# Products with v of an attention kernel issued for eight key tiles at once, with eleven rooms for transposed probabilities

### Which function is being tuned?

```python
def _L0_gnn_ref(x, spatial_encoding, edge_encoding, Wq, Wk, Wv, Wo):
    ...
    q = split_heads(x @ Wq.T)
    k = split_heads(x @ Wk.T)
    v = split_heads(x @ Wv.T)
    bias = (spatial_encoding + edge_encoding)[:, None]
    a = jnp.einsum('bhnd,bhmd->bhnm', q, k) * scale + bias
    row_nonzero = jnp.any(a != 0, axis=-1, keepdims=True)
    a = jnp.where(row_nonzero, a, -jnp.inf)
    p = jax.nn.softmax(a, axis=-1)
    p = jnp.where(jnp.isnan(p), 0.0, p)
    o = jnp.einsum('bhnm,bhmd->bhnd', p, v)
    o = o.transpose(0, 2, 1, 3).reshape(B, N, D)
    return o @ Wo.T
h = jnp.maximum(_layernorm(x, axis=-1), 0.0)
x = x + _L0_gnn_ref(h, adj, adj, L0_gnn_Wq, L0_gnn_Wk, L0_gnn_Wv, L0_gnn_Wo)
```

### What was edited?

The products with v of all eight key tiles of a query tile are issued together, in every eighth tick, where two key tiles were issued in every second tick. `probsT` has eleven rooms, where it had four; the copy into a room waits for the products of the block that was in that room before. The number of matmuls, transposes and copies stays. The launch asks for a smaller DMA scratch area.

```diff
--- before.py
+++ after.py
@@ -24,25 +24,12 @@
 BIG = 3.0e38
...
 T_LAG = 10
 PV_LAG = 12
+PV_TILES = 8
+ROOMS = 11
 DVE_BLOCKS = (1, 3, 7)
 TAIL = PV_LAG + 5
...
@@ -157,7 +144,7 @@
         v_sb = sb("v_sb", [P, 2, T, P])
         adj_sb = sb("adj_sb", [P, T, N])
         probs = sb("probs", [P, 2, J, N])
-        probsT = sb("probsT", [P, 4, J * P])
+        probsT = sb("probsT", [P, ROOMS, J * P])
         neg_max = sb("neg_max", [P, 2, T * J])
         row_sum = sb("row_sum", [P, 2, T * J])
         keep = sb("keep", [P, 16])
@@ -227,6 +214,18 @@
 
         block = ctx.enter_context(nc.Block())
 
+        def room(i):
+
+            return i % BSLOTS % ROOMS
+
+        def before_in_room(i):
+
+            n = i % BSLOTS
+            last = n - 1
+            while last % BSLOTS % ROOMS != n % ROOMS:
+                last -= 1
+            return i - n + last
+
         def wait(eng, s, value):
 
             if not isinstance(value, int) or value > 0:
@@ -496,7 +495,7 @@
                                                probs[:, t % 2, j, mi * P:(mi + 1) * P], ident[:, :])
                 last.then_inc(block_done, 1)
 
-            def products(tile, half_index, gi, t, mi):
+            def products(tile, tile_i, half_index, gi, t, mi):
 
                 brought(pe, tile, mi)
                 if mi == 0 and t % 4 == 0:
@@ -504,7 +503,7 @@
                 for j in range(J):
                     last = nc.tensor.matmul(o_acc[j * HD:(j + 1) * HD, (t % 4) * P:(t % 4 + 1) * P],
                                             v_sb[:, gi % 2, mi, j * HD:(j + 1) * HD],
-                                            probsT[:, mi % 4, j * P:(j + 1) * P],
+                                            probsT[:, room(tile_i * 8 + mi), j * P:(j + 1) * P],
                                             start=mi == 0, stop=mi == 7, tile_position=(0, j * HD))
                 last.then_inc(pv_done, 1)
 
@@ -546,11 +545,12 @@
                         else:
                             bb, gg = b, gu
                         side_part(bb, gg, u, p, end, unit_index(b, first, last, gu, u))
-                    if tick % 2 == PV_LAG % 2:
+                    if (tick - PV_LAG) % PV_TILES != PV_TILES - 1:
                         continue
-                    for i in (tick - PV_LAG - 1, tick - PV_LAG):
+                    for i in range(tick - PV_LAG - PV_TILES + 1, tick - PV_LAG + 1):
                         if not (first and i < 0) and i < BSLOTS:
-                            products(b * G * T + i // 8, b * G * 2 + i // 32, i // SLOTS % G, i // 8 % T, i % 8)
+                            products(b * G * T + i // 8, i // 8, b * G * 2 + i // 32, i // SLOTS % G, i // 8 % T,
+                                     i % 8)
 
             def tail():
                 for unit in END:
@@ -612,11 +612,11 @@
                 for j in range(J):
                     wait(act, parts[j], count * 16 * 4)
 
-            def bring(tile, mi):
-
+            def bring(b, i):
+                tile, mi = b * G * T + i // 8, i % 8
                 act.wait_ge(block_done, tile * 8 + mi + 1)
-                wait(act, pv_done, tile * 8 + mi - 3)
-                nc.scalar.activation(probsT[:, mi % 4, :], blockT[:, mi % 2, :], ACT.Copy).then_inc(act_brought, 1)
+                wait(act, pv_done, b * BSLOTS + before_in_room(i) + 1)
+                nc.scalar.activation(probsT[:, room(i), :], blockT[:, mi % 2, :], ACT.Copy).then_inc(act_brought, 1)
 
             def bring_o(half_index, pv_count, o_used):
 
@@ -641,7 +641,7 @@
                     g, t, mi = tick // SLOTS, tick % SLOTS // 8, tick % 8
                     i = tick - T_LAG
                     if i % 8 not in DVE_BLOCKS and not (first and i < 0) and i < BSLOTS:
-                        bring(b * G * T + i // 8, i % 8)
+                        bring(b, i)
                     if tick < BSLOTS and mi % 2 == 1:
                         j, s = mi // 2, tick // 2
                         act.wait_ge(max_done, b * STEPS + s + 1)
@@ -815,8 +815,8 @@
                     if i % 8 in DVE_BLOCKS and not (first and i < 0) and i < BSLOTS:
                         tile, m = b * G * T + i // 8, i % 8
                         dve.wait_ge(block_done, tile * 8 + m + 1)
-                        wait(dve, pv_done, tile * 8 + m - 3)
-                        nc.vector.tensor_copy(probsT[:, m % 4, :], blockT[:, m % 2, :]).then_inc(dve_brought, 1)
+                        wait(dve, pv_done, b * BSLOTS + before_in_room(i) + 1)
+                        nc.vector.tensor_copy(probsT[:, room(i), :], blockT[:, m % 2, :]).then_inc(dve_brought, 1)
 
                     for s, gu, u, _, _ in PLAN:
                         step = tick - (s - INVERT_STEPS - 1)
@@ -891,7 +891,7 @@
         "ident": np.eye(P, dtype=np.float32), "pick": pick.reshape(2 * 4 * J, 4, P),
     }
     arrays = {f"in_{n}": a for n, a in arrays.items()}
-    nc = bacc.Bacc("TRN2", target_bir_lowering=False, num_devices=1)
+    nc = bacc.Bacc("TRN2", target_bir_lowering=False, num_devices=1, dynamic_dma_scratch_size=1024)
     aps = [nc.dram_tensor(n, a.shape, mybir.dt.from_np(a.dtype), kind="ExternalInput").ap() for n, a in arrays.items()]
     out = nc.dram_tensor("out", (B, N, D), F32, kind="ExternalOutput").ap()
     adj_gnn(nc, *aps, out)
```

### What did one profiled run look like?

How to read it: one execution, slowest core, us unless ns; L and a number is a source line. 1 busy time by engine, 2 the same in 40 slices (tenths; PEclk the granted TensorE clock), 3 DMA queues, 4 the chain that set the end, 5 groups by cost and what they waited for, 6 DMA issues and landing times.

```text
span 3137.0 us, 83137 instructions
## 1 busy us (share of the span) xinstructions
PE 3063.6 (98%) x30272; PEld 2230.7 (71%) x30272; DVE 2093.9 (67%) x3781; ACT 2122.6 (68%) x3716; POOL 51.4 (2%) x132
## 2 busy tenths in 40 slices
PE   6999999999999999999999999999989999999999
PEld 4777767777677776777667776677766777767775
DVE  5667756677467774677656776567765677756675
ACT  4777756777467774677647776577765677757784
POOL 0000000000000000000000000000000000000000
PEclk8999999999999999999999999999999999999999
DMA  7322432224322243222432234322343223432221
GB/s 240 114 74 75 114 113 80 74 68 125 96 80 70 70 134 88 80 66 74 137 85 80 65 81 130 89 75 67 89 118 94 70 70 90 124 87 64 63 62 41
DMA packets 235499, 283.41 MB, mean 90 GB/s; under 512 B 38544, under 2 KB 133904, under 8 KB 234288
## 3 DMA queue, kind: packets, MB, share of 16 engines
q1 hardware_dynamic: 235056, 277.63, 31.9%
HBM read 120.19 MB, written 23.07 MB: 46 GB/s over the span
## 4 chain that ended last, share of the span: by engine, by line
PE 91%; issue 3%; SPq 2%; DVE 2%; DMA 1%; ACT 1%; DVEq 0%; ACTq 0%; POOL 0%; POOLq 0%
PE blockT L495 27%; PE scores L530 20%; PE o_acc L505 17%; PE side L465 16%; PE side L481 6%; SPq L332 2%; PE side L476 1%; PE scores L481 1%; PE side L469 1%; DVE probsT L819 1%; DMA xbuf<-in_x 1%; PE side L448 1%; ACT part_hi L597 0%; PE scores L465 0%; SPq L322 0%
## 5 line engine op out<-in xcount | busy, mean ns | idle before, releaser
L810 DVE CUSTOM_DVE_ANT_0 scores<-scores,adj_sb 128x1024 f32<-128x1024 f32 x1024 | 1260.6, 1231 | 743.8 <-PE scores L530 740.8
L650 ACT ACTIVATE probs<-scores,neg_max 128x1024 f32<-128x1024 f32 x1024 | 1141.7, 1115 | 270.8 <-DVE neg_max L810 220.1
L495 PE MATMUL blockT<-ident,probs 128*128 128x128 f32 x8192 | 1159.8, 274 | 8.0 <-DVE probsT L819 4.2
L619 ACT ACTIVATE probsT<-blockT 128x512 f32<-128x512 f32 x1280 | 753.9, 597 | 607.6 <-PE blockT L495 602.6
L495 PEld LDWEIGHTS blockT<-ident,probs 128*128 128x128 f32 x8192 | 985.9, 141 | 235.6 <-issue 32.2
L530 PE MATMUL scores<-k_stack,q_stack 128*128 128x512 f32 x2048 | 752.6, 449 | 34.7 <-issue 28.4
L505 PE MATMUL o_acc<-probsT,v_sb 128*32 128x128 f32 x16384 | 660.1, 279 | 0.4 <-ACT oT L625 0.4
L465 PE MATMUL side<-hT_hi,w_part 128*128 128x512 f32 x1488 | 622.8, 432 | 2.6 <-DMA w_part<-wv_split 2.6
L819 DVE COPY probsT<-blockT 128x512 f32<-128x512 f32 x768 | 526.5, 686 | 88.1 <-PE blockT L495 81.6
L505 PEld LDWEIGHTS o_acc<-probsT,v_sb 128*32 128x32 f32 x16384 | 385.3, 109 | 264.1 <-issue 207.2
L530 PEld LDWEIGHTS scores<-k_stack,q_stack 128*128 128x128 f32 x2048 | 306.6, 189 | 239.3 <-issue 218.7
(11 more groups left out here) (62 smaller groups left out, 812.6 us busy)
## 6 DMA issues: line engine op xcount, KB each, us to landing
xbuf<-in_x SPq DMA_DIRECT2D x128, 256.0 KB, 3.2
adj_sb<-in_adj SPq DMA_DIRECT2D x64, 512.0 KB, 4.2
k_stack<-part_hi SPq DMA_DIRECT2D x504, 64.0 KB, 2.0
k_stack<-part_lo SPq DMA_DIRECT2D x504, 64.0 KB, 2.0
q_stack<-part_hi SPq DMA_DIRECT2D x504, 64.0 KB, 2.0
q_stack<-part_lo SPq DMA_DIRECT2D x504, 64.0 KB, 2.0
out<-xbuf SPq DMA_DIRECT2D x64, 256.0 KB, 2.1
w_part<-wk_split SPq DMA_DIRECT2D x31, 512.0 KB, 4.4
```

What stands on the lines that cost most here:

```text
L495: last = nc.tensor.transpose(blockT[:, mi % 2, j * P:(j + 1) * P], probs[:, t % 2, j, mi * P:(mi + 1) * P], ident[:, :])
L619: nc.scalar.activation(probsT[:, mi % 4, :], blockT[:, mi % 2, :], ACT.Copy).then_inc(act_brought, 1)
L650: nc.scalar.activation(probs[:, t % 2, j, :], scores[:, s % 2, :], ACT.Exp, bias=neg_max[:, g % 2, t * J + j:t * J + j + 1], scale=-1.0, a ...
L810: nc.vector.tensor_tensor_reduce(out=scores[:, s % 2, :], in0=scores[:, s % 2, :], in1=adj_sb[:, t, :], scale=-2.0, scalar=BIG, op0=ALU.ad ...
```

### How fast was the old version?

| What | Value |
|---|---|
| Time, median of 3 runs | 3135.37 us (3135.21 to 3136.39) |
| Span of the profiled execution, which is its own time as the profile has it | 3137.0 us |
| TensorE weight loads (PEld) busy | 2230.7 us, 71% of the span |
| VectorE (DVE) busy | 2093.9 us, 67% |
| ScalarE (ACT) busy | 2122.6 us, 68% |
| DMA engines, mean busy share | 31.9% on the queue that carries nearly all |
| Mean granted TensorE clock | 0.990 of full speed |

### Faster or slower?

Change in run time: -2.5%.

The changed kernel takes 3058.41 us (median of 4 runs, 3053.76 to 3060.41) against 3135.29 us of the kernel before (4 runs): a ratio of 0.9751, with a 95% interval from 0.9737 to 0.9765. It is 77 us faster. The span of the profiled execution is 3051.9 us, and the granted clock of TensorE is 0.992 of full speed, as good as unchanged.

The account below looks back on a forecast made before the run. The prediction took TensorE to bound the kernel nearly everywhere; 768 fewer crossings were worth at most 190 to 285 us, of which some 95 us would survive ScalarE waits, giving 3,040 us, with a range of 2,945 to 3,125.

Parts of the forecast that it names:

- TensorE bounds the kernel before: Whole kernel before the change: TensorE is the limit nearly everywhere, busy 3063.6 us of the 3137.0 us span.
- A passage costs 0.25 to 0.37 us, 190 to 285 us in all: Entering and leaving column-tiled products: 0.37 us a group, 0.25 if a third is hidden; 768 fewer save at most 190 to 285 us.
- In pairs without a side part TensorE waits for ScalarE: Product-free tick pairs without side work: TensorE needs about 1.3 to 1.5 us, ScalarE 1.86 us, so TensorE waits.
- Where a side part of 0.69 us falls into the pair, TensorE stays the limit: Tick pairs holding a 0.69 us side part: TensorE, not ScalarE, remains the limit.
- About a quarter of the pairs have no side part, so somewhat under half of the gain survives, 95 us: Over all tick pairs: about a quarter lack side work, so somewhat under half the bound survives, some 95 us.
- The strongest way to the other side, 1.5 us of idle time of ScalarE in every burst: In 256 bursts ScalarE idles some 1.5 us: 384 us lost against 285 gained, near 3,230 us; slower given 0.11.

### Why was the prediction right, and where it missed?

The prediction gave 3,040 us (2,945 to 3,125); 3058.41 us were measured, against 3135.29 us before. **Main cause:** with all eight key tiles in one group, TensorE passes into the column-tiled products and out again 256 times, not 1,024 times. One passage, in and out, costs about 0.32 us where the next matmuls are scores, so by this estimate about 245 us were to be had. Some 168 us of them did not arrive: the products now come in bursts of 1.88 us, and TensorE waits around them for VectorE and ScalarE, which is shown for at least 94 us of the 168 us. What remains is 77 us.

- *TensorE bounds the kernel before.* Right. With half of the columns of the exponential, of the row minimum and of the copies left out in seven batches of eight, the kernel with two key tiles fell only from 3136.75 to 3108.79 us.
- *A passage costs 0.25 to 0.37 us, 190 to 285 us in all.* Right. A query tile (four pairs of ticks) with much side work, from the start of its first scores to that of the next tile, fell from 11.64 to 10.66 us with three passages less, 0.33 us each. In a tile without side work, three pairs without products or waits of 1.36 us and one with the burst of 3.42 us make 7.50 us against 8.43 us, 0.31 us each. Times 768, that is 238 to 251 us. With one key tile per group, 1,024 further passages cost 269 us, 0.26 us each; there a group also stands between transposes, and a pair grew by 0.28 us. The Trainium skill says, on its page "TensorEngine Tiling (Array Packing)", section "Tiling Modes", that a change of the tiling mode drains TensorE. The traces fit this, with about 0.14 us in the products of each group and the rest in what stands behind it (scores 0.66 instead of 0.47 us). No run separates a drain from other costs of the change, such as the weight loader's idle time around each group.
- *In pairs without a side part TensorE waits for ScalarE.* Half right. It waits for both. With half the exponential alone left out the changed kernel was 35 us faster, with half the row minimum alone 40 us, with both and the copies halved 120 us (one run each). What the prediction left out is VectorE's order: a copy stands in its queue behind the row minimum, which waits for the next scores, so transposes wait for the copy although VectorE is busy for only 68% of the span. The Trainium skill's page "TensorE: Matmul & The Clock Gate", section "Part 1: The HAM clock gate (the "warmup" mystery)", calls ScalarE's and VectorE's queues strictly first in, first out. The trace agrees: the copy at 1343.69 us starts when the row minimum before it is as good as done (1342.54 us, taking 1.23 us).
- *Where a side part of 0.69 us falls into the pair, TensorE stays the limit.* Half right. In four pairs with side work the chain holds TensorE alone, 10.66 us. But where the side part ends a projection, VectorE's copy stands behind the projection's low part, which waits for ScalarE's high part. In the first and the fifth query tile of the second group of heads the chain leaves TensorE for 2.0 and 2.2 us there, and these tiles gained only 0.16 and 0.29 us. In the fifth it did so before as well, at less cost: that pair grew by 2.06 us (3.15 to 5.21 us), where the longer burst adds 1.88 - 0.57 = 1.31 us.
- *About a quarter of the pairs have no side part, so somewhat under half of the gain survives, 95 us.* This is the step that missed. By the plan it is 26 pairs of 128, but the loss isn't confined to them. The size was 77 us, about a third of 245 us. In the second and third groups of heads, three tiles of eight gained 0.6 to 1.1 us, three gained 0.3 us or less, and two lost 0.5 to 0.6 us. A burst lets VectorE and ScalarE run dry (1.58 and 1.25 us of idle time behind the burst in a tile without side work), and the tile pays for it where its other pairs hold too little side work for them to catch up, or side work that itself passes through both. The share that survives was not worked out from these waits, so that 95 us came near 77 us is in part luck.
- *The strongest way to the other side, 1.5 us of idle time of ScalarE in every burst.* The idle time was nearly of that size in a tile without side work, 1.25 us, and there the kernel did get slower, 8.43 to 9.00 us. Pairs with side work hid most of it elsewhere.

The prediction said nothing of copies that wait for a room of `probsT`. Eleven rooms with products of two key tiles made no difference (a ratio of 1.0005). In the changed kernel copies did wait for products, 24.1 us on ScalarE and 8.7 us on VectorE, on each only seven times, as often as one batch follows another; what that costs the kernel was not measured.

A shorter burst kept no more. With four key tiles at once, 512 passages fewer are worth 164 us by the same estimate, and the kernel took 3086.71 us, 50 us less than before.

With the three operations halved, eight key tiles took 2938.20 us and two took 3108.79 us, 171 us apart instead of 77 us. So at least 94 us of the 168 us are shown to be waits for these two engines. Full passages in seven batches would have given 7/8 x 245 + 1/8 x 77 = 224 us. Of the missing 53 us a part is the wait behind the projections: the first and fifth tiles of the second group gained 0.6 to 0.7 us less than the 0.98 us of a tile that kept all, and their projections were not halved. The rest was not taken apart.

### What carries over to other kernels?

Count the passages between column-tiled and full-width matmuls, and price one by the starts on both sides of it, not by the busy time: here one cost about 0.3 us, as much as 11 further matmuls of the burst. A longer group saves passages but starves the engines that live on the matmuls in between: here 1.58 and 1.25 us behind a burst of 1.88 us, with two buffers on each side. The gain arrived where other TensorE work stood in the pairs around the burst and did not itself pass through those engines. Look at the stretch with the least side work first, and at the order of the followers' queues, not only at the sum of their work.

### What did the runs show of the hardware?

- A group of n column-tiled products of 128 columns took 0.36 us for n = 8, 0.57 us for 16, 1.01 us for 32 and 1.88 us for 64, counted in the profile's records: about 0.027 us each and 0.14 us for the group, from start to start.
- The scores behind a group of products showed 0.66 us in the chain and behind projections or transposes 0.47 us; transposes behind products 0.59 us and behind scores 0.44 us. The cost of a passage therefore lies about half in the group itself (0.14 us) and half in what follows it (0.19 or 0.15 us).
- TensorE's new waits, 0.3 to 0.7 us each on its weight loader in the tile without side work, did not lower its granted clock: 1.00 of full speed over that tile's 9 us, and 0.992 over the whole changed kernel against 0.990 before.
